# Edge sums of a graph layer: additions that read PSUM, and a new order of VectorE's work in a slot

### Which function is being tuned?

```python
h = silu(edge_scalars @ fc_w1 / sqrt(8)) * 1.679
w = h @ fc_w2 / sqrt(64)
w_a, w_b, w_c, w_d = split(w, 4)                    # 64 columns each
xg0, xg1 = y0[edge_src], y1[edge_src]               # gathered rows
ea0, ea1 = edge_attr[:, :1], edge_attr[:, 1:4]
mid0 = w_a * xg0 * ea0
mid1 = w_b * einsum('euc,ec->eu', xg1, ea1) / sqrt(3)
mid2 = (w_c * xg0)[:, :, None] * ea1[:, None, :]
mid3 = (w_d * ea0)[:, :, None] * xg1
agg = segment_sum(concat(mid0, mid1, mid2, mid3), edge_dst, n)
```

### Which lines change?

ScalarE's copy into `stage` is gone, and with it the semaphore that counted it. VectorE's addition waits for TensorE's sums of both groups of its pair and reads them in PSUM; TensorE's `sums` of a pair waits for the additions of the pair two before it. In VectorE's slot the selection is that of the next pair and stands between the first and the second product, behind both additions of the pair before; the one-hot tile of the next two pairs is made last in an even slot. The first one-hot tile and the first selection stand ahead of the loop.

```diff
-            def evacuate(p):
-                act.wait_ge(S["sel_done"], 2 * p + 2)
-                if p >= 2:
-                    act.wait_ge(S["added"], 2 * p - 2)
-                A.copy(stage[:, p % 2], ps[:, 5 + p % 2, 0:8 * WIN].rearrange("p (q b w) -> p q b w", q=2, b=4)).then_inc(S["z_evac"], 1)
...
                 node_slot(p)
-                evacuate(p)
                 late_slot(p)
...
             def add(g, base):
                 z = zT[:, 0:4, bass.ds(base, WIN)]
-                dve.wait_ge(S["z_evac"], g // 2 + 1)
+                p, q = divmod(g, 2)
+                dve.wait_ge(S["sel_done"], 2 * p + 2)
                 if g > 0:
                     dve.wait_ge(S["added"], g)
-                V.tensor_tensor(z, z, stage[:, g // 2 % 2, g % 2], ALU.add).then_inc(S["added"], 1)
+                V.tensor_tensor(z, z, ps[:, 5 + p % 2, q * 4 * WIN:(q + 1) * 4 * WIN].rearrange("p (b w) -> p b w", b=4), ALU.add).then_inc(S["added"], 1)
...
+            one_hot(0)
+            selection(0, 0)
             for p in range(PAIRS):
-                i, h = divmod(p, 2)
-                if h == 0:
-                    one_hot(i)
-                selection(i, h)
                 products(2 * p)
-                products(2 * p + 1)
                 if p > 0:
                     bases = [window(2 * p - 2), window(2 * p - 1)]
                     add(2 * p - 2, bases[0])
+                    add(2 * p - 1, bases[1])
+                if p + 1 < PAIRS:
+                    selection((p + 1) // 2, (p + 1) % 2)
+                products(2 * p + 1)
                 node_slot(p)
-                if p > 0:
-                    add(2 * p - 1, bases[1])
+                if p % 2 == 0 and p // 2 + 1 < EDGE_TURNS:
+                    one_hot(p // 2 + 1)
...
                 if p >= 2:
-                    pe.wait_ge(S["z_evac"], p - 1)
+                    pe.wait_ge(S["added"], 2 * p - 2)
```

More of the change, by code:

```diff
@@ L188, in program @@
         hot = work[:, 768:960].rearrange("p (t w) -> p t w", t=TPT)
-        stage = work[:, 960:1344].rearrange("p (s q b w) -> p s q b w", s=2, q=2, b=4)
         stray_cur = work[:, 0:2]
@@ L265, in program @@
             om_ps om_squares om_norm om_scale om_added
-            first_row first_ps gsum_ps slot_base strays_sum flag_ps flag_ready h_ready silu_done w_ready prod_ready hot_done sel_made sel_done z_evac added
+            first_row first_ps gsum_ps slot_base strays_sum flag_ps flag_ready h_ready silu_done w_ready prod_ready hot_done sel_made sel_done added
             stray_hot_done stray_idx_in stray_gathered stray_step_dve stray_step_act stray_step_pe
```

### Where does the old version spend its time?

The page is one execution under the profiler, slowest core; times in us unless marked ns, Lnnn a source line. Parts: engine busy times, 40 slices in busy tenths (PEclk is TensorE's granted clock), DMA queues, the critical chain, the costliest instruction groups (busy, mean ns, idle before and its releaser), DMA issues. The chain is left out here.

```text
span 900.9 us, 25340 instructions
## 1 busy us (share of the span) xinstructions
PE 828.1 (92%) x9783; PEld 585.6 (65%) x9783; DVE 609.1 (68%) x1711; ACT 263.7 (29%) x637; POOL 507.4 (56%) x510
## 2 busy tenths in 40 slices
PE   5799999999999878999999999889979999999994
PEld 5566677666676656776656566679537766677663
DVE  8787788878888888887788788665205434554334
ACT  3633233322333144322333332064211122111220
POOL 4277777777777777777777777304523321332311
PEclk9899999999999999999999999995979999999997
DMA  9435564333333333333333333334322433434200
GB/s 309 143 108 157 163 163 132 104 109 108 109 105 110 111 106 108 106 109 109 108 107 108 106 111 107 103 140 155 133 93 71 153 133 105 146 95 142 73 13 9
DMA packets 51155, 105.45 MB, mean 117 GB/s; under 512 B 12721, under 2 KB 32716, under 8 KB 48994
## 3 DMA queue, kind: packets, MB, share of 16 engines
q0 software_dynamic: 24240, 63.37, 24.5%
q1 hardware_dynamic: 24642, 39.20, 13.2%
q10 hardware_dynamic: 2160, 1.35, 0.5%
HBM read 88.48 MB, written 17.90 MB: 118 GB/s over the span
## 5 line engine op out<-in xcount | busy, mean ns | idle before, releaser
L398 POOL DMA_INDIRECT w_sb<-y_dram,idx_sb x416 | 406.6, 977 | 153.8 <-issue 124.0
L768 DVE TENSOR_TENSOR region<-ps,w_sb 128x384 f32<-128x384 f32 x416 | 210.8, 549 | 0.0
L1200 PE MATMUL ps<-work,region 128*64 128x24 f32 x2496 | 201.1, 216 | 0.0
L1202 PE MATMUL ps<-work,region 128*64 128x24 f32 x2496 | 198.6, 212 | 0.0
L1202 PEld LDWEIGHTS ps<-work,region 128*64 128x64 f32 x2496 | 180.4, 138 | 0.0
L1200 PEld LDWEIGHTS ps<-work,region 128*64 128x64 f32 x2496 | 179.3, 138 | 0.0
L1197 PE MATMUL ps<-work,region 128*64 128x24 f32 x832 | 117.5, 220 | 36.3 <-DVE region L768 34.9
L764 DVE TENSOR_TENSOR region<-ps,w_sb 128x256 f32<-128x256 f32 x208 | 87.6, 421 | 80.1 <-DMA w_sb<-y_dram,idx_sb 76.8
L1198 PE MATMUL ps<-work,region 128*64 128x72 f32 x832 | 135.9, 245 | 0.0
L1197 PEld LDWEIGHTS ps<-work,region 128*64 128x64 f32 x832 | 81.2, 137 | 82.2 <-DVE region L768 61.5
L1174 PE MATMUL ps<-fc_sb,h_sb 64*128 64x256 f32 x832 | 123.0, 416 | 0.6 <-ACT h_sb L512 0.6
(11 more groups left out here) (190 smaller groups left out, 1085.0 us busy)
## 6 DMA issues: line engine op xcount, KB each, us to landing
w_sb<-in_w SPq DMA_DIRECT2D x8, 1024.0 KB, 4.7
zT<-in_w SPq DMA_DIRECT2D x8, 1024.0 KB, 4.9
w_sb<-y_dram,idx_sb POOLq DMA_INDIRECT x416
resid<-in_x SPq DMA_DIRECT2D x5, 640.0 KB, 9.6
y_dram<-region SPq DMA_DIRECT2D x25, 128.0 KB, 2.1
out<-resid SPq DMA_DIRECT2D x5, 640.0 KB, 4.0
buf_dram<-zeros SPq DMA_DIRECT2D x8, 387.0 KB, 3.6
zT<-buf_dram SPq DMA_DIRECT2D x8, 387.0 KB, 5.2
```

The lines of the kernel that those rows point to most:

```text
L398: pool.indirect_dma_start(xg[:, k, j, :], None, y_dram[:], bass.IndirectOffsetOnAxis(ap=idx_sb[:, g, j:j + 1], axis=0)).then_inc(rows_in[k ...
L768: last = V.tensor_tensor(prod[:, b, j, 128:512].rearrange("p (c a u) -> p c a u", c=3, a=2), bc(w[:, j, 128:256].rearrange("p (a u) -> p a ...
L1200: T.matmul(bank[0:64, c - 1], prod[:, b, j, c * P:c * P + 64], m[:, 0], start=False, stop=(j == GT - 1 and c == 3), skip_group_check=True)
L1202: last = T.matmul(bank[64:128, 3], prod[:, b, j, c * P + 64:(c + 1) * P], m[:, c], start=False, stop=(j == GT - 1 and c == 3), skip_group_ ...
```

### How fast was the old version?

| | |
|---|---|
| median of 3 runs | 900.79 us (900.33 to 901.37) |
| profiled execution | 902.87 us, span 900.9 us |
| mean granted TensorE clock | 0.962 of full speed |
| edge stage in the span | first gather at 38.97 us, last addition at 578.52 us |
| busy, share of span: PE / VectorE / ScalarE / GpSimd | 92% / 68% / 29% / 56% |
| VectorE busy, 200 to 250 us | 41.51 of 50 us |
| GpSimd busy, 200 to 250 us | 38.12 of 50 us, 40 gathers |
| TensorE busy, 200 to 250 us | 47.39 of 50 us |

### Faster or slower?

The kernel needs nearly the same time, 0.38% more.

The changed kernel takes 904.7 us in the median of 22 runs (898.48 to 909.17), beside 900.82 us for the kernel before in as many runs: a ratio of 1.0038, 95% interval 1.0024 to 1.0053. It is slower by 3.9 us. The profiled execution took 907.75 us (span 905.8 us, mean granted clock 0.962, as before).

What follows compares the result with a forecast made beforehand. The prediction took GpSimd's back-to-back row gathers to bound the edge stage. From 900.8 us it took 2.9 us for the additions and 0.6 us at the stage's end, giving 897.3 us, range 892.0 to 902.5.

Steps and rivals of the forecast that it cites:

- The gathers' length sets the pace, and spare time on VectorE and ScalarE is worth nothing by itself: Edge stage: GpSimd's back-to-back row gathers set the pace; only a gather's length and the stage's end count.
- A gather that starts while VectorE is in an all-SBUF operation is stretched: Edge stage: 0.95 us undisturbed, 1.30 us beside a selection, 1.06 us beside an addition; excess 11.4 us over 416 gathers.
- Additions that read PSUM leave that class and save about 2.9 us: Each pair's two additions on VectorE stop stretching gathers; given a quarter of the 11.4 us excess, about 2.9 us.
- Selection and one-hot only change their phase: VectorE's slot in the edge stage: both stay all-SBUF and only shift in time; sign left open, no term in the sum.
- The strongest way to slower: Selection meets a gather's start in every pair: 18.2 us of stretch in place of 11.4, near 907 us; slower 0.16.
- 0.6 us at the stage's end, since ScalarE's copy leaves it: End of the edge stage: ScalarE's copy of 0.32 us and a hop go away, saving about 0.6 us.

### Why was the prediction wrong?

The main cause: VectorE's selection (the operation that makes the selection matrix, once per slot, all-SBUF, that is with both inputs in SBUF) moved to a place from which it more often covers the start of one of GpSimd's gathers, and each such gather waits for the selection's end. In the profiled executions selections stretched 36 gathers by 8.7 us before and 53 gathers by 13.2 us after; the gathers' busy time rose from 406.6 to 410.8 us, and GpSimd, which gathers back to back, sets the pace of the stage. With the new order alone the kernel took 905.1 us; with the selection put back ahead of the first product, the one-hot tile moved to odd slots to go with it, and all else of the change kept, 898.79 us; with the selection left in its new place but made in two halves, 895.83 us, against 904.7 us for the change and 900.82 us before. The counts of 36 and 53 are less certain than these times: the one trace of the new order alone, of an execution of 902.56 us, has 37.

- *The gathers' length sets the pace, and spare time on VectorE and ScalarE is worth nothing by itself*: right. Taking ScalarE's copies away and tying VectorE to TensorE's sums, in the old order, gave 899.24 us beside 900.66 us before. VectorE's waiting for rows fell from 76.8 to 58.4 us in the changed kernel and to 34.6 us in the one with halved selections, which is the fastest.
- *A gather that starts while VectorE is in an all-SBUF operation is stretched*: right, and sharper than I had it. In 84 gathers stretched by over 0.1 us by a selection, the end came 0.81 to 0.83 us after the selection's end, where an undisturbed gather takes 0.95 us. So the loss is what is left of that one operation. The Trainium skill, "SBUF — State Buffer", section "SBUF: two separate sides", calls the port pair that VectorE and GpSimd share an exclusive lock that a VectorE operation with two SBUF inputs takes against a GpSimd operation that reads SBUF. The trace agrees in which operations stretch a gather: 205 gathers of the changed kernel began inside a product, which has one input in PSUM, and weren't stretched. The section has the lock last for the whole instruction of whichever started first, and there the measurement differs: 19 selections of the changed kernel began 0.05 to 0.3 us after a gather did, and took 0.55 to 0.56 us like the others.
- *Additions that read PSUM leave that class and save about 2.9 us*: right in kind, wrong in size. Additions had stretched 13 gathers by 0.8 us before, and none after. I had given them a quarter of the gathers' excess (11.4 us beyond 0.95 us each), somewhat under their share of the all-SBUF time. With the direct reads alone the kernel was 1.4 us faster than before (ratio 0.9982, interval 0.9967 to 0.9996), where this term and the 0.6 us at the stage's end came to 3.5 us. What is left of a short operation when a gather starts is short, 0.26 us at most, and the selection at 0.55 us took two thirds of the excess alone.
- *Selection and one-hot only change their phase, "which I can't sign"*: this is the step that failed. The change moves the selection between the first and the second product of a slot; I set what that costs to zero, and it was the largest term: +4.4 us from selections and +0.3 us from one-hot tiles in the two traces. With the selection put back, and the one-hot tile with it, the kernel was 5.9 us faster than with the whole change (898.79 against 904.7 us).

  The traces show how it comes about. In the new order the first product of a slot is what waits for rows, in 48 of 104 slots (7 before, when the second product waited in 67). Half of these waits end within 0.28 us after a gather's start, three quarters within 0.4 us. Product work of 1.35 us and two additions with the 0.21 us wait between them stand between the wait and the selection, which in three of four cases starts 2.07 to 2.09 us after the wait's end. With 0.28 us that is about 2.36 us after a gather's start. Undisturbed gathers start every 1.25 us, so one starts at 2.50 us; the selection begins just ahead of it and covers its start. Of the slots whose first product had waited, 33 of 47 that a selection follows had a gather stretched by it; of the other 56, 19 had. In the old order node work of changing length stood between the wait (then the second product's) and the selection, the distance varied from 2.1 to 3.2 us, and 22 of 66 had one. No run moves the selection by a part of the period alone, so that it is this distance that matters is read from the traces, while that the selection's place matters is shown by the runs.
- *The strongest way to slower*, the selection meeting a gather's start at a fixed distance, is what came. I had written 18.2 us of stretch (all 104 pairs, 0.175 us each) and 907 us; it was 13.2 us (53 gathers, 0.25 us each) and 904.7 us. I had also set these 18.2 us, of selections alone, against the 11.4 us of all gathers before, of which the selections had about two thirds, so that the closeness of the two times is in part luck. It had the mechanism and got too small a chance, 0.16, and the range of 892.0 to 902.5 us left its outcome out.
- *0.6 us at the stage's end, since ScalarE's copy leaves it*: right in size, the reason only in part. From the last gather's end to the last addition's end it took 6.05 us in place of 6.75 us. With the direct reads alone, in the old order, it took 6.71 us, so the missing copy by itself won next to nothing; with the new order alone, copy kept, it took 6.44 us.

Put together, by the profiled executions: 4.2 us on the gathers less 0.7 us at the end is 3.5 us; the medians differ by 3.9 us.

### What carries over to other kernels?

Where GpSimd's gathers set the pace, VectorE's operations with two SBUF inputs are a cost on GpSimd, and a long one costs more than its share: look at what VectorE is in when a gather starts. Before an operation is moved, add up the fixed time from the event that its engine waits for to its new place, and compare it with the period of the bottleneck; here a fixed distance near twice the period went with a meeting in 33 of 47 slots, a varying one with 22 of 66. Cutting the long operation in two gave 8.9 us here, more than its move had cost.

### What did the runs show of the hardware that was not expected?

The wait is decided at the gather's start and lasts to the end of one operation. Gathers that started in the first of two back-to-back halves of the selection did not wait for the second: one that started 0.14 us into the first half took 1.04 us, where the whole selection 0.10 us ahead of a gather made it 1.26 us. VectorE lost almost nothing in return: its selections took 0.553 us in the mean in the changed kernel, where more of them met a gather, and 0.556 us before. It lost only where the two began together. A selection that began 0.05 us ahead of a gather (224.76 against 224.81 us) took 0.55 us and the gather 1.32 us; the two that began 0.03 us ahead of one, at 272.01 and 282.08 us, took 0.62 us, and their gathers were not stretched. The first of them, GpSimd's row and VectorE's:

```profile
272.04 0.94 POOL L397 DMA_INDIRECT w_sb<-y_dram,idx_sb  x1 [0.30 <-issue]
...
272.01 0.62 DVE L789 TENSOR_TENSOR work<-work,ea_sb 128x384 f32<-128x384 f32 x1
```
